# The phases and exponents of an S4 wave on ScalarE, head by head, in place of GpSimd products and whole-tile operations

## What was changed

ScalarE makes `phase` and `decay` for every tile as it did for the first: one activation per head on 128 x 128 elements, which takes the head's factor as its scale. In the loop these 16 activations stand at the head of an iteration, before the copy of x, instead of behind the first layer norm's estimate. GpSimd has no products left, and two semaphores go.

```diff
-            def first_phases():
-                act.wait_ge(s_pre_act, 6)
+            def phases(T):
+                if isinstance(T, int) and T == 0:
+                    act.wait_ge(s_pre_act, 6)
+                else:
+                    act.wait_ge(s_frac, T)
                 for k in range(HT):
-                    a = act.activation(phase[:, k, :], steps_b[:, :], ACT.Identity, scale=z_turn[:, k:k + 1],
-                                       bias=quarter[:, :])
+                    a = act.activation(phase[:, k, :], steps_b[:, :], ACT.Identity,
+                                       scale=z_turn[:, bass.ds(T * HT + k, 1)], bias=quarter[:, :])
                 a.then_inc(s_quarter, 1)
-            def first_decays():
-                act.wait_ge(s_pre_act, 3)
+            def decays(T):
+                if isinstance(T, int) and T == 0:
+                    act.wait_ge(s_pre_act, 3)
+                else:
+                    act.wait_ge(s_u, T)
                 for k in range(HT):
-                    a = act.activation(decay[:, k, :], steps_b[:, :], ACT.Exp, scale=z_re[:, k:k + 1])
+                    a = act.activation(decay[:, k, :], steps_b[:, :], ACT.Exp,
+                                       scale=z_re[:, bass.ds(T * HT + k, 1)])
                 a.then_inc(s_decay, 1)
-            def quarters(T):
-                act.wait_ge(s_phase, T)
-                act.activation(phase[:, :, :], phase[:, :, :], ACT.Identity, bias=quarter[:, :])\
-                    .then_inc(s_quarter, 1)
-            def decays(T):
-                act.wait_ge(s_arg, T)
-                act.activation(decay[:, :, :], decay[:, :, :], ACT.Exp).then_inc(s_decay, 1)
...
             for n in range(KB, KB + 5):
                 row_sum(n, n)
-            quarters(1)
+            phases(1)
             decays(1)
             square_1(0, 1, KB + 5)
...
                 square_1(*n)
                 rstd_guess(*n, stat_1, s_ssq1, s_log1, s_y1)
-                if waves:
-                    quarters(t + 1)
-                    decays(t + 1)
                 high_1(*n)
...
             with act.Fori(1, TILES - 1) as t:
+                phases(t + 1)
+                decays(t + 1)
                 copy_x(t + 1)
                 step(t, 0, True)
                 step(t, 1, False)
...
-            def wave(dst, z, T):
-                return pool.tensor_tensor(dst[:, :, :],
-                                          z[:, bass.ds(T * HT, HT)].unsqueeze(2).broadcast_to((P, HT, P)),
-                                          steps_b[:, :].unsqueeze(1).broadcast_to((P, HT, P)), ALU.mult)
-            def waves(T):
-                pool.wait_ge(s_frac, T)
-                wave(phase, z_turn, T).then_inc(s_phase, 1)
-                pool.wait_ge(s_u, T)
-                wave(decay, z_re, T).then_inc(s_arg, 1)
...
             top_over_partitions(0)
-            waves(1)
             top_over_partitions(1)
-            waves(2)
-            with pool.Fori(1, TILES - 2) as t:
-                waves(t + 2)
```

More of the change, by code:

```diff
@@ L176, in program @@
         s_xt_sb = sem("x_transposed_copied")
-        s_phase = sem("phase_ready")
-        s_arg = sem("exponent_ready")
         s_quarter = sem("quarter_turn_added")
@@ L638, in _ @@
             act.activation(wexp, wexp, ACT.Exp).then_inc(s_pre_act, 1)
-            first_decays()
+            decays(0)
             act.preload_act_table_set("trig_and_small")
@@ L645, in _ @@
             act.activation(z_turn[:, :], ps_a[:, 0, 0:P], ACT.Copy).then_inc(s_pre_act, 1)
-            first_phases()
+            phases(0)
             for n in range(4):
```

## What the kernel has to compute

```python
dtA = A * dt[:, None]                                  # A complex, (128 heads, 64 states)
Cc = B * C * (jnp.exp(dtA) - 1.0) / A
V = jnp.exp(dtA[:, :, None] * ell)                     # ell = 0 .. 1023
h = 2.0 * jnp.einsum('chn,hnl->chl', Cc, V).real       # (32, 128, 1024)
h = h + einsum('bsi,oi->bso', layernorm(h), attn_weight) + attn_bias
x = layernorm(h)
gates = softmax(einsum('bsi,ei->bse', x, Wr))
h = h + einsum('bsi,oi->bso', x, W) + b + lora_mix(x, gates, A, Bm)
```

## Baseline

| what | value |
|---|---|
| median of three runs | 872.59 us (872.27 to 874.11) |
| profiled execution, its own time | 872.14 us |
| span in the profile | 870.3 us |
| TensorE busy | 787.7 us, 91% |
| VectorE busy | 599.4 us, 69% |
| ScalarE busy | 338.6 us, 39% |
| GpSimd busy | 70.1 us, 8% |
| ScalarE, quarter turn on the whole tile | 15 times, 17.0 us |
| ScalarE, exponential on the whole tile | 15 times, 15.6 us |
| granted TensorE clock, mean | 0.97 of full speed |

### Profiler output for the unedited kernel

How to read it: one execution, slowest core, us unless ns; L and a number is a source line. 1 busy time by engine, 2 the same in 40 slices (tenths; PEclk the granted TensorE clock), 3 DMA queues, 4 the chain that set the end, 5 groups by cost and what they waited for, 6 DMA issues and landing times.

```text
span 870.3 us, 15171 instructions
## 1 busy us (share of the span) xinstructions
PE 787.7 (91%) x5826; PEld 401.7 (46%) x5826; DVE 599.4 (69%) x1141; ACT 338.6 (39%) x561; POOL 70.1 (8%) x40
## 2 busy tenths in 40 slices
PE   0345699999999999999999999999999999999994
PEld 0323254544455454545455454545445454555442
DVE  7787857576877767676877767676877777675431
ACT  5986424242524243342524243342525242342210
POOL 0011002020201002020202001020202011000000
PEclk9778799999999999999999999999999999999998
DMA  7796923333234233333333233333333323333321
GB/s 286 195 172 121 175 50 73 69 77 72 60 72 84 51 75 73 64 77 69 63 73 81 61 68 73 64 77 67 72 73 71 72 61 72 67 63 70 67 49 48
DMA packets 189993, 72.48 MB, mean 83 GB/s; under 512 B 175348, under 2 KB 183668, under 8 KB 189976
## 3 DMA queue, kind: packets, MB, share of 16 engines
q1 hardware_dynamic: 189976, 72.27, 38.4%
HBM read 13.52 MB, written 16.78 MB: 35 GB/s over the span
## 4 chain that ended last, share of the span: by engine, by line
PE 58%; DVE 15%; issue 13%; ACT 10%; SPq 1%; DMA 1%; POOL 1%; DVEq 0%; ACTq 0%; POOLq 0%
PE ps_g L434 27%; PE ps_g L410 20%; PE ps_a L399 6%; DVE h_tok L933 2%; DVE y L919 2%; ACT junk L579 2%; ACT L566 2%; DVE h_tok L894 2%; DVE m_im L885 2%; PE ps_g L445 2%; ACT turn_u L566 2%; ACT x_tok L593 2%; DVE stat L905 1%; PE ps_x L388 1%; SPq L317 1%
## 5 line engine op out<-in xcount | busy, mean ns | idle before, releaser
L410 PE MATMUL ps_g<-wa_hi,x 128*128 128x512 f16 x1024 | 273.0, 383 | 11.3 <-DVE h_tok L933 6.0
L434 PE MATMUL ps_g<-wf_hi,x 128*128 128x512 f16 x1024 | 273.5, 380 | 8.6 <-DMA wf_lo<-stage 7.7
L410 PEld LDWEIGHTS ps_g<-wa_hi,x 128*128 128x128 f16 x1024 | 98.3, 98 | 133.6 <-issue 16.5
L410 PE MATMUL ps_g<-wa_lo,x 128*128 128x512 f16 x512 | 155.0, 382 | 0.0
L434 PE MATMUL ps_g<-wf_lo,x 128*128 128x512 f16 x512 | 153.1, 381 | 0.0
L434 PEld LDWEIGHTS ps_g<-wf_hi,x 128*128 128x128 f16 x1024 | 98.7, 99 | 117.6 <-issue 9.5
L573 ACT ACTIVATE junk<-ps_a,stat 128x1024 bf16<-128x1024 f32 x32 | 35.6, 1114 | 141.7 <-DVE stat L897 141.7
L995 DVE SCALAR_TENSOR_TENSOR result<-ps_g,unscale,h_tok 128x1024 f32<-128x1024 f32 x32 | 41.1, 1285 | 71.9 <-PE ps_g L445 71.9
L742 POOL TENSOR_TENSOR phase<-z_turn,steps_b 128x1024 f32<-128x1024 f32 x15 | 39.0, 2598 | 571.7 <-DVE turn_u L864 557.5
L399 PE MATMUL ps_a<-turn_u,m 128*32 128x128 f32 x2048 | 65.8, 283 | 19.6 <-DVE m L888 14.8
L579 ACT ACTIVATE junk<-h_tok,stat 128x1024 bf16<-128x1024 f32 x32 | 36.7, 1148 | 108.4 <-DVE stat L937 108.4
(11 more groups left out here) (157 smaller groups left out, 774.1 us busy)
## 6 DMA issues: line engine op xcount, KB each, us to landing
out<-result SPq DMA_DIRECT2D x32, 512.0 KB
x_raw<-in_x SPq DMA_DIRECT2D x64, 64.0 KB
stage<-in_L_ffn_W SPq DMA_DIRECT2D x8, 512.0 KB, 15.2
h_tok<-in_L_attn_weight SPq DMA_DIRECT2D x2, 512.0 KB, 6.1
x<-in_L_attn_weight SPq DMA_DIRECT2D x2, 512.0 KB, 8.5
result<-in_L_attn_weight SPq DMA_DIRECT2D x2, 512.0 KB, 9.9
x<-x_tok SPq DMA_TRANSPOSE x64, 3.2
x<-stage SPq DMA_TRANSPOSE x64, 3.2
```

Of the source, the lines that this page charges most:

```text
L410: mm = pe.matmul(ps_g1[:, o, :], x1_part(part)[:, k, :], ws[:, k, o * HALF:(o + 1) * HALF], start=k == 0 and part == 0 and ws is wa_hi, st ...
L434: pe.matmul(ps_g2[:, o, :], xs[:, k, :], ws[:, k, o * HALF:(o + 1) * HALF], start=k == 0 and xs is x2_hi and ws is wf_hi, stop=False)
```

## On the chip

Change in run time: -1.1%.

| what | before | after |
|---|---|---|
| median | 872.43 us (4 runs) | 862.67 us (862.41 to 863.13, 4 runs) |
| ratio to before | | 0.9886, 95% interval 0.9868 to 0.9903 |
| profiled execution, its own time | 872.14 us | 862.90 us |
| span in the profile | 870.3 us | 861.1 us |

A forecast was written before the change was run, and what follows sets the result against it. The prediction took TensorE, busy 91% of the span, to bound the kernel. It summed 872.6 - 6.4 (TensorE's wait) + 0.4 (prologue) = 866.6 us, with a range of 864.5 to 870.5 us.

The forecast's parts named there:

- u would be 1.03 us sooner: VectorE's product making u, in nearly every tile: without GpSimd beside it, 1.22 us instead of 2.25 us, ready 1.03 us sooner.
- TensorE's wait for the split LoRA projections: TensorE's transpose in the tile loop waits for VectorE 13 times, 0.49 us each; the whole 6.4 us should go.
- The other half microsecond would become slack: Per tile in the loop, the rest of u's 1.03 us beyond the 0.49 us wait becomes slack, as TensorE waits for nothing.
- ScalarE's 5.6 us would fit at the head of the loop: Eight phases and eight exponents per tile, 5.6 us, fit ScalarE's 5.75 us idle before copying x; the loop pays nothing.
- The prologue would pay 0.4 us: Before the loop, 3.4 us more precede the row sums; a wait covers 3.22 us, the rest may cost 0.2 to 0.5 us.
- The sum of 866.6 us: Whole kernel's forecast time: 872.6 us less the 6.4 us wait plus 0.4 us for the prologue.
- The slower way, by dynamic addresses of the scale: In the loop, 16 operations with register-addressed scales pay 0.4 us more each, 6.4 us; near 900 us; chance of slower 0.07.

## Afterwards

### Why the gain was larger than predicted

The main cause of the gain is what the prediction named: GpSimd's product of the phases held VectorE off while it made u (a tile's wave, the product `turn_u<-decay,turn_u`), and TensorE waited for what VectorE does behind it. What the prediction had too small is the price of that wait, 9.1 us and not 6.4 us. With nothing changed but that GpSimd starts both its products after u, the old kernel took 862.58 us, as fast as the whole change at 862.67 us; with an unused product of the same size put back beside the changed kernel it took 871.26 us. The Trainium skill, page SBUF — State Buffer, section SBUF: two separate sides, says that a VectorE operation with two SBUF inputs and a GpSimd operation that reads SBUF exclude each other: whichever starts first runs to its end, and the other is blocked until then. The traces agree: behind unused products of 2.38, 2.81 and 3.67 us, u ended 1.08, 1.08 and 1.07 us after GpSimd, and VectorE's next operation, the second residual, with one input in PSUM, took 1.28 us beside GpSimd as it does alone.

The points one by one:

- **u would be 1.03 us sooner.** Right: it takes 1.22 us in every tile, where it took 2.25 us in 13 of 16.
- **TensorE's wait for the split LoRA projections, which it transposes, 0.49 us in 13 iterations, 6.4 us in all, would go.** The wait went, but this is the step that failed: the term was mis-sized. The prediction took the idle time shown before the transpose for the cost of the stop. The stop was worth 0.70 us an iteration, 9.1 us in all, since the iterations went from 48.66 to 47.96 us; with 9.1 in place of 6.4 the sum is 863.9 us. A row's idle time counts from the modelled end of the matmul in front. In an unbroken stream two matmuls start 0.216 us apart, while the profile's row of each is 0.38 us long, so some 0.16 us of every stop hides under the drawn end; another 0.05 us comes behind it, as the next matmul starts 0.16 us after the transpose instead of 0.11 us. The sum 0.49 + 0.16 + 0.05 is 0.70 us. Of stops shown as 0.49, 0.55 and 1.34 us TensorE paid 0.70, 0.76 and 1.54 us, 0.20 to 0.21 us more each time, and with an unused GpSimd product of six heads in place of eight 0.27 us was paid where the list of waits showed nothing. The Trainium skill, page Perfetto Trace Analysis, section Tensor Engine Instruction, says that a matmul's reported end is an estimate and not a measurement. In the trace 0.38 us rows start 0.216 us apart, so a row's end doesn't mark when the next matmul could begin; no run here measures the true end.
- **The other half microsecond would become slack.** Right in kind, but it is 0.33 us and not 0.54 us, by the same mistake: 1.03 us less 0.70. The rows bear it out: where TensorE doesn't wait, the projections are ready 0.38 us before the transpose needs them, and a transpose that waits costs 0.05 us more behind it. When u was late by 0.60, 1.03, 1.09 and 1.88 us, TensorE paid 0.27, 0.70, 0.76 and 1.54 us.
- **ScalarE's 5.6 us would fit at the head of the loop.** Right: they took 5.5 us, with 0.34 us to spare before the copy of x. The place matters: with the same sixteen activations behind the first norm's guess the kernel took 873.39 us in its one run, and the gain was gone.
- **The prologue would pay 0.4 us.** It did not: ScalarE's last row sum of the weights, behind the added activations and on which the next weights' scale hangs, began at 68.22 us instead of 68.36 us. The activations began 0.55 us earlier than the whole-tile ones had. In the old prologue GpSimd's first exponents lasted until 47.16 us, and VectorE's weight operation that overlapped them (two SBUF inputs) took 1.88 us and ended 1.07 us behind GpSimd; in the changed kernel it took 1.28 us. The 3.22 us of idle time ahead of the row sum took the rest of the 3.4 us; the row sum still waited 0.20 us for its data.
- **The sum of 866.6 us.** It is 3.9 us too high: 2.7 us of it is the under-read wait (9.1 against 6.4) and 0.5 us the prologue (0.4 us of cost forecast, 0.1 us of gain found, which is inside the scatter, as one trace each of the changed kernel with unused products of 8 and 12 heads reached the loop at 118.8 and 120.5 us); the remaining 0.7 us lies within the spread of the medians, whose ratio is known to 0.17% each way.
- **The slower way, by dynamic addresses of the scale.** It did not occur: eight phases took 3.17 us in the loop and 3.2 us in the prologue, with a fixed address.

Half of the change bought nothing: with the exponents given back to GpSimd and only the phases on ScalarE the kernel took 862.47 us. What the new kernel does with ScalarE's head-by-head operations is thus one way to keep GpSimd off VectorE's product; a moved wait does as much.

### What to carry to other kernels

When a VectorE operation with two SBUF inputs takes longer in some places than in others, lay GpSimd's timeline beside it: an unused product there can cost as much as a used one, and moving one wait may free as much time as moving the work. On the bounding TensorE, measure a stop by the distance between starts, with and without it, and multiply that; TensorE's idle figure left 0.2 us out of each of these stops and showed none of a stop of 0.27 us. A period read from a loop's own landmarks settles it, and so does an iteration that happens to lack the disturbance, as the last one did here before anything was changed.

### What the runs showed of the hardware

- GpSimd is held off as well: its product took 1.90 us when it started alone and 2.71 to 2.81 us when VectorE was in a product of two SBUF inputs at its start. Whoever came first finished first: VectorE's product, begun at 423.42 us, took its usual 1.22 us, and GpSimd's, begun at 423.68 us, took 2.71 us.
- A longer GpSimd product is not broken into: VectorE's u waited through one of 3.67 us and ended 1.07 us after it.
- GpSimd's product costs 1.90 us for 128 x 1024 elements, where a VectorE product of that size takes 1.22 us and ScalarE's eight phases 3.17 us. The slowest of the three disturbed nobody.
